# Attention scores on 64x64 TensorE tiles with four heads each, values in two bursts, and a new order on every engine

**Profile.** One profiled execution on the slowest core, in us unless ns is written; L12 is line 12 of the kernel. 1 busy time (PEld: TensorE's weight loads), 2 busy tenths in 40 slices (PEclk: granted clock), 3 DMA queues, 4 the chain that ended last, 5 costly groups with the idle time before them and its releaser, 6 DMA issues.

```text
span 104.1 us, 5448 instructions
## 1 busy us (share of the span) xinstructions
PE 85.1 (82%) x2406; PEld 68.4 (66%) x2406; DVE 71.6 (69%) x250; ACT 57.2 (55%) x148; POOL 52.8 (51%) x93
## 2 busy tenths in 40 slices
PE   5999699997899699599299598269972999999890
PEld 3576579876787688388197477246871887777650
DVE  1001487989989999969749789198287289996730
ACT  1525167667495485246459297074745149757472
POOL 6810200223487796929634831951858335985400
PEclk9999999999999999999999999965599759999999
DMA  0763300000000000000000100010001001011011
GB/s 25 197 156 99 128 0 0 6 3 6 6 0 9 6 3 0 6 6 6 0 6 6 50 6 6 0 50 4 6 6 50 6 6 50 6 57 50 6 50 50
DMA packets 4119, 2.97 MB, mean 29 GB/s; under 512 B 960, under 2 KB 4096, under 8 KB 4096
## 3 DMA queue, kind: packets, MB, share of 16 engines
q1 hardware_dynamic: 3872, 2.56, 8.1%
q10 hardware_dynamic: 224, 0.07, 0.3%
HBM read 1.57 MB, written 1.05 MB: 25 GB/s over the span
## 4 chain that ended last, share of the span: by engine, by line
PE 70%; issue 13%; DVE 8%; ACT 3%; DMA 2%; POOL 1%; DVEq 0%
PE bank L390 10%; PE bank L366 9%; PE bank L305 5%; PE bank L415 5%; PE bank L349 4%; PE bank L310 4%; PE bank L350 4%; PE bank L319 4%; PE bank L327 3%; PE bank L401 3%; PE bank L335 3%; PE bank L342 3%; DMA phi_w<-in_L_conv_w_phi_dram 2%; PE bank L357 2%; PE bank L325 2%
## 5 line engine op out<-in xcount | busy, mean ns | idle before, releaser
L366 PE MATMUL bank<-k_pad,q_two 32*32 32x32 f32 x1024 | 11.3, 193 | 6.5 <-issue 6.5
L390 PE MATMUL bank<-prob_t,v_win 32*32 32x32 f32 x1024 | 12.0, 199 | 5.2 <-issue 5.1
L390 PEld LDWEIGHTS bank<-prob_t,v_win 32*32 32x32 f32 x1024 | 10.6, 110 | 7.9 <-issue 7.7
L366 PEld LDWEIGHTS bank<-k_pad,q_two 32*32 32x32 f32 x1024 | 9.8, 104 | 6.9 <-issue 6.4
L1183 POOL TENSOR_TENSOR rstd<-ve,minus_half 128x2 f32<-128x2 f32 x8 | 5.6, 698 | 17.2 <-DVE ve L872 17.0
L1205 POOL TENSOR_TENSOR diff<-near,row_max 128x384 f32<-128x384 f32 (+1 forms) x9 | 6.9, 763 | 12.1 <-DVE row_max L898 11.9
L1211 POOL TENSOR_TENSOR prob<-expd,row_inv 128x512 f32<-128x512 f32 (+1 forms) x9 | 8.6, 951 | 5.3 <-DVE row_inv L908 5.3
L1196 POOL TENSOR_TENSOR rstd<-ve,minus_half 128x2 f32<-128x2 f32 (+1 forms) x9 | 6.1, 675 | 9.1 <-DVE lift L947 9.1
L270 PE MATMUL bank<-warm_rows 128*128 128x256 bf16 x48 | 8.0, 309 | 1.2 <-DVE warm_rows L796 1.2
L1219 POOL TENSOR_TENSOR prob<-prob,narrow_prob 128x384 f32<-128x384 f32 (+1 forms) x9 | 8.2, 914 | 0.5
L650 ACT ACTIVATE expd<-diff 128x896 f32<-128x896 f32 (+1 forms) x9 | 7.8, 869 | 0.3 <-POOL diff L1205 0.2
(11 more groups left out here) (125 smaller groups left out, 235.3 us busy)
## 6 DMA issues: line engine op xcount, KB each, us to landing
x_all<-in_x_dram SPq DMA_DIRECT2D x8, 128.0 KB, 3.2
out_dram<-out_all SPq DMA_DIRECT2D x7, 128.0 KB, 1.7
qkv_rows<-in_L_attn_qkv_w_dram SPq DMA_DIRECT2D x1, 192.0 KB, 2.6
out_dram<-out_all SPq DMA_DIRECT2D x2, 64.0 KB, 1.6
proj_rows<-in_L_attn_proj_w_dram SPq DMA_DIRECT2D x1, 64.0 KB, 2.6
ffn_k<-in_L_ffn_kernel_dram SPq DMA_DIRECT2D x1, 64.0 KB, 2.2
proj_bias<-in_L_attn_proj_b_dram SPq DMA_DIRECT2D x1, 64.0 KB, 3.8
theta_w<-in_L_conv_w_theta_dram SPq DMA_DIRECT2D x1, 32.0 KB, 2.0
```

The source lines that it names most:

```text
L366: last = mm(bank[PARTS[p][3]][q, w * KW:(w + 1) * KW], q_two[q, u % SLOTS, w, :, :].rearrange("p e q -> p (e q)"), k_pad[q, u % SLOTS, w * ...
L390: last = mm(ps_pv(p)[q, at:at + QUAD], v_win[q, u % SLOTS, w, :], prob_t[q, p % SLOTS, w - first * WHALF, :], start=True, stop=True)
```

**Starting point.**

| | us |
|---|---|
| median of 3 runs (lowest, highest) | 106.66 (106.22, 107.45) |
| the profiled execution | 105.82 |
| its span, first to last instruction | 104.1 |

**Reference program.**

```python
phi, theta, g = w_phi @ x, w_theta @ x, w_g @ x        # each reshaped to (b, 128, 128)
attn = softmax(theta.T @ phi, axis=1)
x = w_mask @ reshape((attn @ g.T).T) + x
t = tokens(x)                                          # (b, 256, 128)
q, k, v = heads(layernorm(t) @ qkv_w.T)                # 8 heads of 16
for radius in (4, 8):                                  # |i - j| <= radius
    out += softmax(where(dist <= radius, q @ k.T / 4, -max)) @ v
t = t + (out / 2) @ proj_w.T + proj_b
t = t + fp8(layernorm(t)) @ fp8(ffn_kernel) + bias
```

**Patch.** Six edits, all in one step.

**Scores on 64x64 tiles.** `copy_kq` makes four copies of q instead of two (`q_four`), each keeping one head in four by the new `four_mask` and zeroing the rest. A 64-channel by 4 x 16 query tile times 64 channels by 32 keys gives four heads at once. A unit is 16 windows x 2 = 32 matmuls instead of 64. `TWO = 0` leaves `scores_two` without windows, and it is not called.

**Values in two bursts.** `weigh_values(p, s)` does one half of the windows; `pick_even` waits for both.

**Twelve opening matmuls** instead of nine; the later `keep_warm` counts go from 3, 3, 7, 4, 3, 9, 5, 5 to 4, 5, 6, 5, 5.

**All orders anew** on PE, ACT, DVE and POOL. `four_mask` costs DVE one more small reduction, in `make_masks`.

```diff
+FOUR = 4
+SIDE = C // 2
+TWO = 0
...
-        q_two = sb("q_two", [C, SLOTS, WINDOWS, 2, QW])
+        q_four = sb("q_four", [C, SLOTS, WINDOWS, FOUR, QW])
...
-            def scores(p):
-                u, first, count = PARTS[p][:3]
+            def scores_four(p):
+                u = PARTS[p][0]
                 pe.wait_ge(qk_done, u + 1)
-                for w in range(first * WHALF, (first + count) * WHALF):
-                    for i in range(PAIRS):
-                        q = slice(QUAD * i, QUAD * (i + 1))
+                for w in four_wins(p):
+                    for i in range(2):
+                        q = slice(SIDE * i, SIDE * (i + 1))
                         last = mm(bank[PARTS[p][3]][q, w * KW:(w + 1) * KW],
-                                  q_two[q, u % SLOTS, w, :, :].rearrange("p e q -> p (e q)"),
+                                  q_four[q, u % SLOTS, w, :, :].rearrange("p e q -> p (e q)"),
...
-            def weigh_values(p):
+            def weigh_values(p, s):
...
-                for w in range(first * WHALF, (first + count) * WHALF):
+                for w in range(s * WHALF, (s + 1) * WHALF):
...
-            begin_warm(9)
+            begin_warm(12)
...
             def copy_kq(u):
...
-                for e in range(2):
-                    last = nc.scalar.activation(q_two[:, u % SLOTS, :, e, :],
+                for e in range(FOUR):
+                    last = nc.scalar.activation(q_four[:, u % SLOTS, :, e, :],
                                                 ps_q.rearrange("p (w q) -> p w q", q=QW),
-                                                ACT.Copy, scale=parity_mask[:, e:e + 1])
+                                                ACT.Copy, scale=four_mask[:, e:e + 1])
...
-                act.wait_ge(pv_mm, p + 1)
+                act.wait_ge(pv_mm, halves_through(p))
...
+                v.tensor_reduce(four_mask[:, :], head_mask[:, :].rearrange("p (i e) -> p e i", e=FOUR),
+                                AX.X, ALU.add).then_inc(parity_made, 1)
```

More of the change, by code:

```diff
@@ L160, in nwin, with two_wins, four_wins, halves_through @@
             return PARTS[p][2] * WHALF
+        def two_wins(p):
+            u, first, count = PARTS[p][:3]
+            return range(first * WHALF, first * WHALF + count * TWO // 2)
+        def four_wins(p):
+            u, first, count = PARTS[p][:3]
+            return range(first * WHALF + count * TWO // 2, (first + count) * WHALF)
+        SCORES = (TWO > 0) + (TWO < WINDOWS)
+        def halves_through(p):
+            return sum(PARTS[o][2] for o in range(p + 1))
         def sides(p):
@@ L376, in lay_narrow @@
                    start=False, stop=True, skip_group_check=True).then_inc(narrow_mm, 1)
-            def weigh_values(p):
-                u, first, count = PARTS[p][:3]
-                before = before_in(p, 4)
-                for o in before:
-                    pe.wait_ge(t2_done, o + 1)
-                if p > 0 and not before:
-                    pe.wait_ge(e_done, UNITS)
-                pe.wait_ge(probt_done, p + 1)
-                for w in range(first * WHALF, (first + count) * WHALF):
+            def weigh_values(p, s):
+                u = PARTS[p][0]
+                if s == PARTS[p][1]:
+                    before = before_in(p, 4)
+                    for o in before:
+                        pe.wait_ge(t2_done, o + 1)
+                    if p > 0 and not before:
+                        pe.wait_ge(e_done, UNITS)
+                    pe.wait_ge(probt_done, p + 1)
+                for w in range(s * WHALF, (s + 1) * WHALF):
                     at = w * QUAD
@@ L390, in weigh_values @@
                         last = mm(ps_pv(p)[q, at:at + QUAD], v_win[q, u % SLOTS, w, :],
-                                  prob_t[q, p % SLOTS, w - first * WHALF, :], start=True, stop=True)
+                                  prob_t[q, p % SLOTS, w - PARTS[p][1] * WHALF, :], start=True, stop=True)
                 last.then_inc(pv_mm, 1)
@@ L476, in _ @@
             column_attention(5)
+            project_g(4)
             project_v(2)
+            lay_mask(2)
+            turn_proj()
             lay_narrow(1)
-            project_g(4)
-            scores(2)
+            scores_four(2)
+            weigh_values(0, 0)
+            weigh_values(0, 1)
+            turn_z(3)
             mix_tokens(4)
             apply_bilinear(6)
-            weigh_values(0)
+            project_v(3)
             lay_narrow(2)
             project_g(5)
+            project_kq(3)
@@ L486, in _ @@
+            mix_tokens(5)
+            lay_mask(3)
             column_attention(6)
-            turn_z(3)
-            lay_mask(3)
-            mix_tokens(5)
-            project_v(3)
-            project_kq(3)
+            turn_z(4)
+            project(0)
+            scores_four(3)
+            project_g(6)
+            project_kq(4)
+            weigh_values(1, 0)
+            weigh_values(1, 1)
             lay_mask(4)
-            project(0)
-            turn_z(4)
-            project_g(6)
@@ L496, in _ @@
-            scores(3)
             mix_tokens(6)
-            weigh_values(1)
+            project_v(4)
             lay_narrow(3)
-            project_kq(4)
-            project_v(4)
+            scores_four(4)
+            turn_z(5)
             project(1)
+            apply_bilinear(7)
+            project_kq(5)
+            lay_narrow(4)
+            project_v(5)
+            column_attention(7)
+            lay_mask(5)
+            weigh_values(2, 0)
+            weigh_values(2, 1)
+            scores_four(5)
@@ L503, in _ @@
+            turn_z(6)
+            project(2)
+            project_g(7)
+            project_kq(6)
             turn_t2(0)
[L504 to L507 removed]
+            weigh_values(3, 0)
             turn_z2(0)
[L509 to L516 removed]
@@ L517, in _ @@
-            scores(5)
-            turn_z(6)
+            mix_tokens(7)
+            lay_mask(6)
+            lay_narrow(5)
+            scores_four(6)
+            weigh_values(3, 1)
+            feed_forward(0)
+            project_v(6)
+            lay_narrow(6)
+            project(3)
             turn_t2(1)
+            lay_mask(7)
             turn_z2(1)
-            lay_mask(6)
-            project_kq(6)
-            mix_tokens(7)
-            lay_narrow(5)
-            weigh_values(3)
-            scores(6)
```

357 lines of the change are left out of this document (175 added, 182 removed).

**Estimate beforehand.** PE was taken to stop at ends of 256-instruction blocks, each arriving in about 3.75 us. From 105.82 us: -6.0 in the scores' stretch, +0.4 in the opening, -1.6 at the end, giving 98.6 us; range 94 to 104.5.

**After the run.** Faster: a run takes 6.1% less time than it did.

The median went from 107.06 us (106.22 to 107.89, 4 runs) to 100.04 us (99.83 to 100.99, 4 runs): a ratio of 0.939, interval 0.929 to 0.949. The forecast was 98.6 us, range 94.0 to 104.5. A later set of runs of the changed kernel on another chip gave 99.17 us (98.20 to 101.42, 6 runs), ratio 0.931 (0.927 to 0.934). Ratios and their intervals here leave out executions more than 1.5% above the fastest of the same kernel.

What follows compares the result with a forecast made beforehand.

Steps and rivals of the forecast that it cites:

- The stops: PE idles at ends of 256-instruction blocks, eight times from 25 to 81 us; afterwards no stop over 1.2 us before 70.
- the stretch: Scores' stretch, 18.65 to 81.13 us: DVE's busy share from 42 us on rises from 73% to 86%, gain 6.0 us.
- the opening: Before the first scores: three more warm matmuls cost 0.5 us, longer copies 0.96, earlier `turn_z(0)` returns up to 1.07; net +0.4.
- the end: After the scores' stretch: 1.0 us back if the clock holds, 0.6 from an earlier `turn_probs(8)`; gain 1.6 us (0 to 2.5).
- The one thin block: Values of part 1 to scores of part 4: only 20 slower instructions outside bursts, about 2.6 us, so a 1.1 us stop.
- the rival by which the change does nothing: Whole kernel: stops have another cause than instruction count and stay; 105.6 us, chance 0.10 (105.6 to 107.7).
- The burst: One unit's scores on 64x64 tiles: 1.0 us, bounds 0.64 and 2.6; eight units go from 10.3 to 8.0 us.
- that rival: Score bursts take 2.6 us each, PE at 91% needs 62.5 us, all of the old stretch; 104.6 us, chance 0.05.
- DVE becomes the bound: Scores' stretch: PE's work falls to 44.4 us, instructions need 39.2, DVE has 50.5 us and so becomes longest.
- Cutting the values at no price and for no gain: Values' bursts: instructions stay 256; cutting matters only where something stands between the halves, for two parts; no gain taken.
- ACT's copies hidden behind DVE: `copy_kq` grows 0.96 us a unit, 7.7 in all; ACT reaches 75% from 42 us on, hidden behind DVE.
- The slower rival: Score bursts: the two 64x64 tiles don't run side by side, 3.8 us a unit; 115.8 us, chance 0.08.

Runs made afterwards that it cites:

- e3: Kernel before the change plus 32 tiny matmuls (64 instructions) behind its nine opening ones; one execution 113.29 us, beside 108.05 of the kernel before.
- e1: Changed kernel with the scores back on 32x32 tiles, new orders and four copies of q kept; 108.30 us, ratio 1.011 to the kernel before.
- e2: Kernel before the change, its orders kept, given the 64x64 score tiles and four copies of q; 102.24 us, ratio 0.960 to the kernel before.
- e5: Changed kernel with 16 moving key columns instead of 32 in the scores; one execution, 101.37 us.
- e6: Changed kernel with 32 stationary query columns instead of 64 in all score windows but the last; one execution, 100.75 us.
- e10: Changed kernel with a 128x256 copy nobody waits for on DVE behind every subtract_max, nine in all; 104.69 us, ratio 0.985 to the kernel before.
- e11: Changed kernel with the values of parts 3 and 5 in one burst each; 102.80 us, ratio 0.957 to the kernel before.
- e7: Changed kernel with two of the four copies of q left out (those heads zero); 98.83 us, ratio 0.929 to the kernel before.
- e8: Changed kernel with nine opening warm matmuls instead of twelve; 100.50 us, ratio 0.947 to the kernel before.
- after_again: The changed kernel itself, a second set of six runs on another chip; 99.17 us, ratio 0.931 to the kernel before.
- e4: Changed kernel with one of the two 64x64 score tiles left out in all windows but the last; one execution, 105.55 us.

**Why the prediction was right, point by point.**

The stops went as forecast, and the total came within 1.4 us. That it came so close is in part luck: the largest term, the stretch, gained half of its forecast, and the opening and the end gave more than theirs.

**The stops are block ends, and fewer instructions end them: shown.** e3 moves them by exactly the instructions put in, e1 brings them back, e2 leaves one of 0.41 us where there were eight, with nothing but the tiles and their copies. Instructions (3,766) and packets (15) came as worked out; the clock stayed at 1.00 in the profiled execution, though not in every one. The one thin block with a stop of 1.1 us did not show; its figures, 2.9 us over 36 instructions, give 81 ns for one and not 60 to 75, and a stop of 0.95 us. The Trainium skill ("Runtime: NRT & Kernel Launch", "Instruction fetch mechanics"), by which the fetch is mostly hidden, does not hold for such bursts: e3 loses 1.85 and 2.45 us at two block ends in a row. So the rival by which the change does nothing falls.

**The burst: mis-sized by half.** I took 1.0 us for a unit, "since what streams is unchanged and the half-clock row follows it". It took 2.05. Whether 16 or 32 columns stream does not count (e5); the stationary columns do (e6). The half-clock row had been read as 72 cycles of moving columns, but 40 ns for a pass on a 32x32 tile at full clock was there beside it, as the tile's own time and not the pace of issue; doubled with the columns it gave the upper bound, 2.6. The Trainium skill ("TensorE: Matmul & The Clock Gate", Parts 2 and 3), from which I had estimated 2.5 us and which I set aside, names the right cause: the load grows with its columns. Measured are 64 ns for a pass, against 78 by the estimate.

I had written that bursts over 2 us would make the prediction wrong. They came, and the time did not go with them. By the arithmetic of that rival, bursts of 2.05 us give 36.4 + 16.4 = 52.8 us of PE, at 91% 58.0 us of stretch and 100.1 us, almost the time measured. It is nevertheless not why in the changed kernel: e6 takes 3.5 us of PE's busy time out of the stretch and gains 0.3 us at most (one execution), and e10 puts 3.6 us on DVE and loses 3.0 to 4.0. With the tiles alone it does fit: in e2 PE is busy for 53.5 of the stretch's 58.87 us, 91%, and leads the chain.

**DVE becomes the bound: right for the whole change, but with the wrong price.** It is not what the end of the stops does by itself, as the sum had it: in e2, without the stops and in the old orders, DVE holds 20% of the chain. I forecast a busy share of 86% from 42 us on, and a gain of 6.0 us. The share was 98%. The gain was 2.9 us, because the work was taken as fixed at 50.5 us and became 55.9: 1.6 us moved over from the opening (6.4 to 4.8), 0.3 from the end, and 3.5 are new. At the stretch's 94% (55.9 of 59.55) the old work would have taken 53.8 us; the 5.4 more took the rest.

Where the new 3.5 us lie is in the groups by line. Of before, and then of the changed kernel, the first layer norm and the second one's variance (count, busy us, mean ns):

```profile
L877 DVE TENSOR_SCALAR z_sb<-t_all,mv,rstd 128x128 f32<-128x128 f32 x14 | 6.3, 489 | 0.1
...
L946 DVE TENSOR_TENSOR ve<-mv,ln_eps 128x2 f32<-128x2 f32 x7 | 1.2, 176 | 0.0
```
```profile
L913 DVE TENSOR_SCALAR z_sb<-t_all,mv,rstd 128x128 f32<-128x128 f32 x14 | 8.3, 632 | 0.0
...
L982 DVE TENSOR_TENSOR ve<-mv,ln_eps 128x2 f32<-128x2 f32 x7 | 2.6, 374 | 0.0
```

These two hold 3.4 of the 3.5 us, with the same shapes and counts. They come with the new orders and not with the tiles: DVE's busy time is 75.2 us in e1 (new orders, old tiles) and 72.2 in e2 (old orders, new tiles). The timelines of DVE and of POOL in the changed kernel say why:

```profile
20.33 0.56 DVE L913 TENSOR_SCALAR z_sb<-t_all,mv,rstd 128x128 f32<-128x128 f32 x2
...
47.09 1.54 DVE L913 TENSOR_SCALAR z_sb<-t_all,mv,rstd 128x128 f32<-128x128 f32 x2
...
48.95 0.69 DVE L982 TENSOR_TENSOR ve<-mv,ln_eps 128x2 f32<-128x2 f32 x1
```
```profile
46.70 1.05 POOL L1247 TENSOR_TENSOR prob<-expd,row_inv 128x512 f32<-128x512 f32 x1 [0.18 <-DVE row_inv L944]
47.71 0.84 POOL L1249 TENSOR_TENSOR narrow_prob<-expd,row_inv 128x384 f32<-128x384 f32 x1
48.62 1.00 POOL L1255 TENSOR_TENSOR prob<-prob,narrow_prob 128x384 f32<-128x384 f32 x1
```

A pair of `z_sb` takes 0.56 us while POOL has no large instruction, and 1.54 beside one; it ends at 48.63, POOL's `narrow_prob` at 48.55. The tiny `ve` ends at 49.64, POOL's `prob` at 49.62. Both times DVE ends when POOL does, within 0.1 us. In the kernel before three of seven pairs overlap a large POOL instruction, in the changed one six of seven. The Trainium skill ("SBUF — State Buffer", "Who interferes with whom") has the rule: VectorE and GpSimd share a pair of ports as an exclusive lock; a `tensor_scalar` can take the pair for the whole instruction, and a `tensor_tensor` with both inputs in SBUF contends with GpSimd's reads. The rows agree; no run here moved the norm away from POOL, so the cause is read and not tested.

**Cutting the values at no price and for no gain: wrong.** I counted instructions and not blocks. e11 puts 3.1 us on it by the profiled spans and 2.8% by the ratios (0.957 to 0.931), as much as the whole stretch gained. What I had said, that a cut matters only where something stands between the halves, was right; that two such parts could be worth a stop was the step left out.

**ACT's copies hidden behind DVE: right.** ACT is at 71% in the second part of the stretch (26.01 of 36.50), and e7 finds 0.2 to 1.0%.

**The opening: 1.0 us off.** I forecast 0.4 us later, and the scores begin 0.6 sooner. Three starts of the first scores give the terms one by one: 18.65 us before, 19.14 in e2 (old order, nine matmuls, four copies), 17.55 in e8 (new order, nine matmuls, four copies) and 18.05 in the changed kernel. So the copies cost 0.5 us where I had 0.96, and the new order brings 1.6 where I had up to 1.07. The three matmuls cost 0.5 as forecast, though three times the 0.23 us that I had named would be 0.7. `turn_z(0)` starts at 13.89 us instead of 14.82, and the products behind it no longer wait in line. These two starts in the changed kernel's timeline of PE:

```profile
13.89 0.41 PE L352 MATMUL bank<-identity,z_sb 128*128 128x128 f32 x2 [0.49 <-DVE z_sb L913]
...
18.05 2.05 PE L396 MATMUL bank<-k_pad,q_four 64*64 64x32 f32 x64 [0.47 <-ACT q_four L671]
```

Behind the opening the profile of e8 is as long as the changed kernel's, 59.55 and 20.70 us; its stretch and its end:

```profile
17.55:77.10 59.55, 54.80 (x1347) 46.70 (x1347) 55.89 (x165) 41.31 (x107) 36.16 (x47) 1.00 0.03 8
77.10:97.80 20.70, 16.50 (x473) 12.50 (x471) 14.43 (x57) 13.21 (x35) 11.08 (x22) 1.00 0.13 41
```

By the ratios, though, nine matmuls are slower than twelve, 0.947 to 0.931. That difference rests on three executions of after_again, 98.20 to 98.32 us. All others agree with the profiles: at a mean granted clock near 1.00 the changed kernel takes 99.83 to 100.05 us and e8 99.25 and 99.52; at 0.98 it is 100.90 to 101.42 and 100.48 to 101.03. So nine save about half a microsecond, except beside those three, which are 1.7 us shorter at the same clock. e11, which begins with twelve too, has the same step at a clock of 1.00 (101.03 twice, and 102.75 to 103.38), and none of e8's six executions shows it. What stays open is its cause. In one of ten profiles that begin with twelve, e5's, the first product of the opening takes 0.70 us where the changed kernel's takes 1.22. From PE's timeline of e5:

```profile
5.07 0.70 PE L322 MATMUL bank<-x_all,bilinear_t 128*128 128x256 f32 x2
```

Its scores start at 16.41 us, 1.64 sooner, which is about that step and the 1.7 us that I had estimated and left out of the sum. None of the four profiles that begin with nine shows it. I had called the long products of the opening "the lower clock by its durations", but the granted clock does not bear that out: it is 1.00 from 5 to 7 us in both profiles. That the twelve let the products become short sooner in some executions fits; it is argued only, and so is the clock as its reason.

**The end: 2.2 us where 1.6 were forecast**, within its bounds (0 to 2.5): the clock held.

**The sum.** -2.9 in the stretch, -0.6 in the opening and -2.2 at the end are the 5.8 us (to rounding) between 105.82 and 100.03. The forecast had -6.0, +0.4 and -1.6. The total was only 1.4 us off because the terms' errors are of both signs and cancel in part. The slower rival, tiles one after another, is ruled out by e4.

**What to carry to other kernels.**

Where small matmuls run in bursts, count PE's instructions, matmuls and weight loads: mark each 256th, and see what lies between two marks; if it is all small passes, take half the instructions with tiles twice as large, even if each is slower, or put large matmuls between the halves of a burst. Any edit ahead, of a few instructions even, moves all later marks, so a small edit can win or lose microseconds that have nothing to do with its own work. When one engine hands the bound to the next, ask of the next one whether its instructions keep their length in the new order, beside other neighbours.
